# A vision block on eight cores: back-half chains rearranged, and the first feed-forward product as five single passes

**Profiler page.** The page is one execution under the profiler, slowest core; times in us unless marked ns, Lnnn a source line. Parts: engine busy times, 40 slices in busy tenths (PEclk is TensorE's granted clock), DMA queues, the critical chain, the costliest instruction groups (busy, mean ns, idle before and its releaser), DMA issues.

```text
span 92.7 us, 1835 instructions; the slowest of 8 cores (92.4 to 92.7 us)
## 1 busy us (share of the span) xinstructions
PE 87.3 (94%) x643; PEld 76.8 (83%) x643; DVE 47.6 (51%) x137; ACT 48.4 (52%) x163; POOL 27.2 (29%) x66
## 2 busy tenths in 40 slices
PE   5999999699999999999999999999999998999960
PEld 4887996399979989997999997979785985899940
DVE  0000368991998899971334667578486370320110
ACT  2200036797632999996814552855617279271500
POOL 7000022107300000000044949826527980500000
PEclk9999999999999999999999999999999999999998
DMA  1979999815799970000000000000000000001011
GB/s 17 295 155 270 254 230 224 186 49 91 139 275 240 237 251 11 0 0 0 0 0 0 7 0 0 0 0 0 11 0 0 0 0 7 0 0 37 0 37 25
DMA packets 3786, 7.07 MB, mean 76 GB/s; under 512 B 1001, under 2 KB 2257, under 8 KB 3778
## 3 DMA queue, kind: packets, MB, share of 16 engines
q1 hardware_dynamic: 3474, 6.69, 30.6%
q10 hardware_dynamic: 304, 0.27, 1.0%
HBM read 6.62 MB, written 0.34 MB: 75 GB/s over the span
## 4 chain that ended last, share of the span: by engine, by line
PE 71%; ACT 15%; DVE 9%; issue 1%; DVEq 0%
PE pair L964 11%; ACT logits L523 8%; PE pair L1263 7%; PE pair L1132 7%; PE pair L1275 7%; PE pair L1004 7%; PE pair L1119 3%; PE pair L1177 2%; PE pair L1170 2%; PE pair L1194 2%; PE pair L1246 2%; PE pair L1233 1%; PE pair L1057 1%; ACT L610 1%; PE pair L1002 1%
## 5 line engine op out<-in xcount | busy, mean ns | idle before, releaser
L964 PE MATMUL pair<-warm 128*32 128x128 f32 x58 | 10.3, 341 | 1.1 <-DVE warm L859 1.1
L964 PEld LDWEIGHTS pair<-warm 128*32 128x32 f32 x58 | 7.5, 139 | 2.9 <-DVE warm L859 1.0
L523 ACT ACTIVATE logits<-logits,neg_rowmax 111x111 f32<-111x111 f32 (+1 forms) x24 | 8.8, 371 | 1.5 <-DVE neg_rowmax L753 1.5
L1263 PE MATMUL pair<-qk,w_ff 96*128 96x111 f32 (+1 forms) x72 | 8.7, 275 | 0.0
L1263 PEld LDWEIGHTS pair<-qk,w_ff 96*128 96x128 f32 x72 | 8.5, 192 | 0.3 <-ACT qk L587 0.3
L1132 PE MATMUL pair<-w_o,ctx_t 96*111 96x192 f32 (+1 forms) x48 | 8.7, 326 | 0.0
L347 POOL TENSOR_SCALAR ve<-mv 111x1 f32<-111x1 f32 (+1 forms) x3 | 0.7, 219 | 24.4 <-DVE mv L698 24.4
L1132 PEld LDWEIGHTS pair<-w_o,ctx_t 96*111 96x111 f32 (+1 forms) x48 | 7.3, 165 | 0.2
L610 ACT ACTIVATE x_t<-pair,vecs 128x111 f32<-128x111 f32 (+1 forms) x18 | 4.8, 346 | 4.8 <-PE pair L1263 4.8
L1275 PE MATMUL pair<-w_ff,x_t 128*111 128x192 f32 (+1 forms) x36 | 6.5, 330 | 0.3 <-ACT x_t L610 0.3
L1004 PE MATMUL pair<-w_tok,x_t 128*111 128x192 f32 (+1 forms) x36 | 6.6, 328 | 0.0
(11 more groups left out here) (162 smaller groups left out, 217.8 us busy)
## 6 DMA issues: line engine op xcount, KB each, us to landing
w_ff<-in_w_ff SPq DMA_DIRECT2D x2, 576.0 KB, 10.5
w_qk_a<-in_w_qk_a SPq DMA_DIRECT2D x2, 384.0 KB, 11.1
w_back<-in_w_back SPq DMA_DIRECT2D x1, 720.0 KB, 8.8
w_tok<-in_w_tok SPq DMA_DIRECT2D x2, 288.0 KB, 4.6
w_o<-in_w_o SPq DMA_DIRECT2D x1, 576.0 KB, 6.1
w_v_a<-in_w_v_a SPq DMA_DIRECT2D x1, 384.0 KB, 9.4
w_qk_b<-in_w_qk_b SPq DMA_DIRECT2D x2, 192.0 KB, 11.0
x_t<-in_x_t SPq DMA_DIRECT2D x2, 166.5 KB, 4.2
```

The source lines that it names most:

```text
L523: act.activation(exp1[0:n, u, at], logits[0:n, u, at], ACT.Exp, bias=neg_rowmax[0:n, u, j:j + 1], accum_out=den1[0:n, u, j:j + 1]).then_in ...
L964: pe.matmul(out[0:32, 0:128], warm[:], warm[:].unsqueeze(1).broadcast_to([128, 4, 32]), start=True, stop=True)
L1263: mm = pe.matmul(ff1_out(g, m), w_ff1[:, k, m * 128:(m + 1) * 128], n3_t[:, g, k, 0:n], start=(k == 0), stop=(k == 1))
```

**Starting point.**

| | us |
|---|---|
| median of 3 runs | 95.22 (94.82 to 95.28) |
| the profiled execution | 94.63 |
| its span, slowest core | 92.7 |
| TensorE busy, products | 87.3 (94%) |
| VectorE, ScalarE, GpSimd busy | 47.6, 48.4, 27.2 |
| share of the chain of waits | TensorE 71%, ScalarE 15%, VectorE 9% |

**Computes.**

```python
h = concat(cls, patches @ W.T + b + pos)
n = ln(h)
q, k, v = (einsum('bse,hed->bhsd', n, w) for w in (w_q, w_k, w_v))   # 8 heads of 96
h = h + (softmax(q @ k.T * 96 ** -0.5 + rel_bias) @ v) @ w_o
n2 = ln(h)                       # outer LayerNorm, without gain
nn2 = ln(n2) * g1 + b1           # inner LayerNorm
scores = sigmoid(nn2 @ Wr + br)  # the 6 lowest of each image are routed
attn = attention(nn2; Wq, Wk, Wv, Wo)       # 12 heads of 16, for the routed rows
pooled = sum(scores / (sum(scores) + 1e-6) * nn2)
mix = (nn2 + scores * pooled) @ Wm + bm      # for the other rows
h3 = n2 + where(routed, attn, mix)
n3 = ln(h3) * g2 + b2
y = h3 + gelu(n3 @ W1 + bf1) @ W2 + bf2      # 192 -> 768 -> 192
out = h + y
```

**Modification.** It does these things. W1 comes as two tensors of 128 and 64 rows into the buffers of w_v, once these have been split; ScalarE rounds it and VectorE forms the remainders; n3 is turned to 128 partitions, rounded by ScalarE, its remainder formed by VectorE, and each 128-wide block of the product is five single passes. The gains and shifts of both back-half LayerNorms are applied ahead of the transposes, from rows (`ln_rows`); the additions of eps go from GpSimd to VectorE; the router's dot product goes from TensorE to VectorE; the mask of the second attention comes in through three more rows of its contraction (`EM`); ranks are used without being added first; `sel_t` and `attn2` are padded to 96 rows of zeros; the pooled sums need no gain. The lists of calls are reordered on all engines, in the front half too.

```diff
+            sp.dma_start(ln_rows[:], a["ln_rows"]).then_inc(ld_rows, 16)
+            sp.dma_start(k2_t[EC:], a["key_image"]).then_inc(ld_apart2, 16)
+            sp.dma_start(q2_heads[EC:], a["query_apart"]).then_inc(ld_apart2, 16)
...
-            sp.dma_start(w_ff1[:], a["w_ff1"]).then_inc(ld_ff1, 16)
+            sp.wait_ge(v_lo_ready, 1)
+            sp.wait_ge(v_both_ready, 1)
+            sp.dma_start(w_ff1_a[:], a["w_ff1_a"]).then_inc(ld_ff1_a, 16)
+            sp.dma_start(w_ff1_b[:], a["w_ff1_b"]).then_inc(ld_ff1_b, 16)
...
+            for x in (sel_t, attn2):
+                pool.memset(x[:], 0.0).then_inc(padded, 1)
             pool.wait_ge(padded, PADS)
+            for x in (n3_hi, n3_lo):
+                for k in range(2):
+                    pool.memset(x[:, k, :, GT:].bitcast(F32), 0.0).then_inc(padded, 1)
...
             def ln2(g):
-                pool.wait_ge(mv2_done, g + 1)
-
-                n = rows_of(g)
-                pool.tensor_scalar(ve2[0:n, g, 0:1], mv2[0:n, g, 1:2], EPS, None, ALU.add).then_inc(ve2_done, 1)
-                pool.tensor_scalar(ve2[0:n, g, 1:2], mv2[0:n, g, 1:2], 1.0 + EPS, EPS * EPS, ALU.mult, ALU.add).then_inc(ve2_done, 1)
-                pool.wait_ge(ve2_done, 2 * g + 2)
-                pool.tensor_tensor(rstd2[0:n, g], ve2[0:n, g], power[0:n], ALU.pow).then_inc(rstd2_done, 1)
+                pool.wait_ge(ve2_done, g + 1)
+                n = rows_of(g)
+                pool.tensor_tensor(rstd2[0:n, g, 1:2], ve2[0:n, g, 1:2], power[0:n, 0:1], ALU.pow).then_inc(rstd2_done, 1)
+                pool.tensor_tensor(rstd2[0:n, g, 0:1], ve2[0:n, g, 0:1], power[0:n, 0:1], ALU.pow).then_inc(rstd2_outer, 1)
...
-            def pool_sums(g):
-                pool.wait_ge(gathered, g + 1)
-                nb = rows_of(g) // TOK
-                wide = [EC, 2, nb]
-                sums = sums2[:, g, 0:2 * SELS].rearrange("p (k n) -> p k n", k=2)[:, :, 0:nb]
-                total = totals[:, g, 0:nb]
-                pool.wait_ge(totals_ready, g + 1)
-                pool.tensor_scalar(s_eps[:, g, 0:nb], total, 1e-6, None, ALU.add).then_inc(s_eps_done, 1)
-                pool.tensor_tensor(pool_b[:, g, :, 0:nb], total.unsqueeze(1).broadcast_to(wide), b1.unsqueeze(2).broadcast_to(wide), ALU.mult).then_inc(pool_b_done, 1)
-                pool.tensor_tensor(pool_g[:, g, :, 0:nb], sums, g1.unsqueeze(2).broadcast_to(wide), ALU.mult).then_inc(pool_g_done, 1)
-                pool.wait_ge(pool_b_done, g + 1)
-                pool.wait_ge(pool_g_done, g + 1)
-                pool.tensor_tensor(pool_sum[:, g, :, 0:nb], pool_g[:, g, :, 0:nb], pool_b[:, g, :, 0:nb], ALU.add).then_inc(pool_sum_done, 1)
...
             def pool_rows(g):
                 n = rows_of(g)
                 nb = n // TOK
                 wide, columns = [EC, 2, nb], [EC, 2, nb, TOK]
                 pool.wait_ge(s_inv_done, g + 1)
-                pool.wait_ge(pool_sum_done, g + 1)
-                pool.tensor_tensor(pooled[:, g, :, 0:nb], pool_sum[:, g, :, 0:nb], s_inv[:, g, 0:nb].unsqueeze(1).broadcast_to(wide), ALU.mult).then_inc(pooled_ready, 1)
+                pool.wait_ge(gathered, g + 1)
+                sums = sums2[:, g].rearrange("p (k n) -> p k n", k=2)[:, :, 0:nb]
+                pool.tensor_tensor(pooled[:, g, :, 0:nb], sums, s_inv[:, g, 0:nb].unsqueeze(1).broadcast_to(wide), ALU.mult).then_inc(pooled_ready, 1)
...
             def ln3(g):
-                pool.wait_ge(mv3_done, g + 1)
-                n = rows_of(g)
-                pool.tensor_scalar(ve3[0:n, g:g + 1], mv3[0:n, g, 1:2], EPS, None, ALU.add).then_inc(ve3_done, 1)
+                n = rows_of(g)
                 pool.wait_ge(ve3_done, g + 1)
                 pool.tensor_tensor(rstd3[0:n, g:g + 1], ve3[0:n, g:g + 1], power[0:n, 0:1], ALU.pow).then_inc(rstd3_done, 1)
...
-            def gain_n3(g):
+            def round_w_ff1():
+                act.wait_ge(v_done, G * QUADS)
+                act.wait_ge(ld_ff1_a, 16)
+                act.copy(w_ff1_hi[:], w_ff1_a[:]).then_inc(ff1_hi_ready, 1)
+                act.wait_ge(ld_ff1_b, 16)
+                act.copy(w_ff1_both[0:EB], w_ff1_b[:]).then_inc(ff1_hi_ready, 1)
+
+            def round_n3(g):
                 act.wait_ge(n3_turned, g + 1)
-                for k in range(2):
-                    n = rows_of(g)
-                    act.activation(n3_t[:, g, k, 0:n], x_bank(g, EC, 2 * GT + k * GT, n), ACT.Identity, bias=b2[:, k:k + 1],
-                                   scale=g2[:, k:k + 1]).then_inc(n3t_ready, 1)
+                n = rows_of(g)
+                act.copy(n3_hi[:, :, g, 0:n], x_bank(g, 128, 2 * GT, 2 * n).rearrange("p (k t) -> p k t", k=2)).then_inc(n3_hi_ready, 1)
...
             copy_qk(3)
             exponent(0, 0)
             copy_qk(4)
+            copy_qk(5)
             exponent(0, 1)
-            copy_qk(5)
+            copy_v(2, 0)
             exponent(0, 2)
-            copy_v(2, 0)
             copy_pt(0, 0)
+            exponent(1, 0)
+            copy_v(2, 1)
             copy_pt(0, 1)
-            copy_v(2, 1)
-            exponent(1, 0)
+            exponent(1, 1)
             copy_pt(0, 2)
             copy_ctx1(0, 0)
-            exponent(1, 1)
+            copy_pt(1, 0)
             copy_ctx1(0, 1)
             copy_ctx1(0, 2)
-            copy_pt(1, 0)
+            copy_ctx1(1, 0)
             copy_pt(1, 1)
-            copy_ctx1(1, 0)
+            round_w_ff1()
             exponent(1, 2)
+            wake()
...
             copy_pt(1, 2)
+            copy_n2(0)
+            exp_score(0)
             copy_ctx1(1, 2)
-            gain_n2(0)
...
+                if g == 0:
+                    dve.wait_ge(eps_ready, 4)
+                    dve.wait_ge(ld_rows, 16)
+                dve.wait_ge(mv2_done, g + 1)
+                dve.scalar_tensor_tensor(out=ve2[0:n, g], in0=eps_gain[0:n], scalar=mv2[0:n, g, 1:2], in1=eps_add[0:n], op0=ALU.mult, op1=ALU.add).then_inc(ve2_done, 1)
+                dve.scalar_tensor_tensor(out=centred[0:n, g], in0=h2[0:n, g], scalar=mv2[0:n, g, 0:1], in1=ln_rows[0:n, 0],
+                                         op0=ALU.subtract, op1=ALU.mult).then_inc(centred2_done, 1)
 
             def ln2(g):
                 dve.wait_ge(rstd2_done, g + 1)
-                standardise(g, nn2, h2, mv2, rstd2[0:rows_of(g), g, 1:2], nn2_ready)
+                dve.wait_ge(centred2_done, g + 1)
+                n = rows_of(g)
+                dve.scalar_tensor_tensor(out=nn2[0:n, g], in0=centred[0:n, g], scalar=rstd2[0:n, g, 1:2], in1=ln_rows[0:n, 1],
+                                         op0=ALU.mult, op1=ALU.add).then_inc(nn2_ready, 1)
+
+            def router(g):
+                dve.wait_ge(nn2_ready, g + 1)
+                n = rows_of(g)
+                dve.scalar_tensor_tensor(out=z_terms[0:n, g], in0=nn2[0:n, g], scalar=1.0, in1=ln_rows[0:n, 2], op0=ALU.mult, op1=ALU.mult,
+                                         accum_out=z[0:n, g:g + 1]).then_inc(z_done, 1)
...
                 dve.scalar_tensor_tensor(out=tied[0:n, g, 0:n], in0=row, scalar=own_score, in1=cst("lower", n)[:, 0:n],
-                                         op0=ALU.is_equal, op1=ALU.mult).then_inc(tied_done, 1)
+                                         op0=ALU.is_equal, op1=ALU.mult, accum_out=n_tied[0:n, g:g + 1]).then_inc(tied_done, 1)
                 dve.wait_ge(less_done, g + 1)
                 dve.wait_ge(tied_done, g + 1)
-                dve.tensor_tensor_reduce(out=junk[0:n, g, 0:n], in0=less[0:n, g, 0:n], in1=tied[0:n, g, 0:n], scale=1.0, scalar=0.0,
-                                         op0=ALU.add, op1=ALU.add, accum_out=rank[0:n, g:g + 1]).then_inc(rank_done, 1)
-                dve.wait_ge(rank_done, g + 1)
-                dve.tensor_scalar(sel[0:n, g, GB:], cst("slot", n), rank[0:n, g:g + 1], None, ALU.is_equal).then_inc(sel_ready, 1)
-                dve.tensor_scalar(unrouted[0:n, g:g + 1], rank[0:n, g:g + 1], float(SEL), None, ALU.is_ge).then_inc(unrouted_ready, 1)
+                dve.tensor_scalar(sel[0:n, g, GB:], cst("slot", n), n_less[0:n, g:g + 1], n_tied[0:n, g:g + 1], ALU.subtract, ALU.is_equal).then_inc(sel_ready, 1)
+                dve.tensor_scalar(unrouted[0:n, g:g + 1], n_less[0:n, g:g + 1], n_tied[0:n, g:g + 1], float(SEL), ALU.add, ALU.is_ge).then_inc(unrouted_ready, 1)
...
+                dve.wait_ge(mv3_done, g + 1)
+                dve.tensor_scalar(ve3[0:n, g:g + 1], mv3[0:n, g, 1:2], EPS, None, ALU.add).then_inc(ve3_done, 1)
+                dve.scalar_tensor_tensor(out=centred[0:n, g], in0=h3[0:n, g], scalar=mv3[0:n, g, 0:1], in1=ln_rows[0:n, 3],
+                                         op0=ALU.subtract, op1=ALU.mult).then_inc(centred3_done, 1)
 
             def ln3(g):
                 dve.wait_ge(rstd3_done, g + 1)
-                standardise(g, n3, h3, mv3, rstd3[0:rows_of(g), g:g + 1], n3_ready)
+                dve.wait_ge(centred3_done, g + 1)
+                n = rows_of(g)
```

(213 more changed lines are left out.)

158 lines of the change are left out of this document (79 added, 79 removed).

**Predicted.** TensorE was taken to set the time, so its work and real idle time count: 1.7 + 0.5 - 0.9 - 0.3 - 0.3 - 1.0 - 0.5 = -0.8 us, giving 94.4 us, range 91.2 to 96.6.

**Effect.** Slower: a run takes 3.2% more time than it did.

The changed kernel takes 98.16 us (98.02 to 101.26, four executions) against 95.12 us of the kernel before: ratio 1.0325, interval 1.0294 to 1.0355. It is 3.0 us slower, above the forecast's range of 91.2 to 96.6. Medians are over all executions of a kernel and ratios over those in the fast state, which leaves out the one of 101.26 us here (one core at a granted clock of 0.965). The profiled execution took 98.20 us, its cores' spans 94.7 to 96.4 us at a granted clock of 0.993 to 1.000.

The account below looks back on a forecast made before the run.

Parts of the forecast that it names:

- The step on TensorE's passes: First feed-forward matrix: loading 128 weight columns sets the pace; 90 passes at 0.110 us, 9.9 against 8.2 us, 1.7 us lost.
- the head: Start of the kernel: fillers move from between the first token products to after the last, weight split sooner; 1.0 us gained.
- loads that hold the head: Rival: the head is held by its loads; about 96.7 us; no chance of its own, slower by over 0.5% had 0.26.
- The small terms: Terms besides W1 passes and head: router 0.9, mask 0.3, scatter 0.3, shorter chains 0.5 gained; two more fillers 0.5 lost.
- router: Router's products leave TensorE, 0.30 us a group of tokens; 0.9 us gained.
- mask: The mask's product leaves TensorE, 0.10 us a group of tokens; 0.3 us gained.
- fillers: Two more fillers on TensorE, four records at 0.77 / 6 us; 0.5 us added.
- scatter: The scatter with full rows may save some 0.3 us.
- the shorter chains: Shorter LayerNorm, score and gain chains: little more gained, as fillers already stood in most of those waits; 0.5 us.
- The strongest way to the other side: Split passes stay near 0.14 us, or loads hold the head; about 96.7 us; slower by over 0.5% had 0.26.

**Why the prediction was wrong.**

The forecast was 94.4 us with 0.57 for faster; measured were 98.16 us against 95.12 us before. The main cause of the loss is the split of the first feed-forward matrix, W1: with that product and what prepares it put back to plain fp32, in halves of 96 rows, and everything else of the change kept, the kernel took 94.93 us, so the split costs 3.2 us. The runs take the whole change apart in three steps:

| us | forecast | measured | measured as |
|---|---|---|---|
| split of W1 | +1.7 | +3.2 | 98.16 against 94.93 |
| new order of the front half | -1.0 | +1.0 | 94.93 against 93.97, both with plain W1 |
| all the rest | -1.5 | -1.0 | 93.97 against 95.01, the kernel before |
| sum | -0.8 | +3.2 | in direct comparison +3.0 |

The step on TensorE's passes was right, in mechanism and nearly in size. It said that loading 128 weight columns sets the pace, that the load of rounded weights costs the same, and that 90 passes at 0.110 us lose 1.7 us against 72 plain records (a record is one product instruction in the trace). Measured were 0.11 us a pass on 112 columns and on 74, loads of 192 ns as of the plain weights, and 1.9 us less (96.26 for 98.16 us) when one pass in five, 18 in all, was left out. The forecast took 8.2 us for the 72 plain records; two groups at its 2.86 us and one at 2.63 us would make 8.35, but the first group's records ran faster, 12 in 1.34 us, which gives the 8.2. The Trainium skill, "TensorE: Matmul & The Clock Gate", section "LDWEIGHTS (loading the stationary operand)", says that a load's time goes with its columns and not with its rows, and gives columns / 1.2 ns, an estimate of 107 ns for 128. The trace's pace of 0.11 us agrees, while one load is recorded with 192 ns, as loads overlap one another in the trace. The pace did not go by the columns alone where the contraction alternated between 128 and 64 rows: the same 128 columns then took 0.20 us a record.

The first step that failed is a term that the sum left out: what making the split costs the other engines. The prediction counted the split only on TensorE. VectorE now forms two remainders of W1, 0.95 and 1.23 us, and one of n3 for each group, in a stretch in which the chain of waits runs on VectorE for almost 12 us. With the two remainders of W1 left out the ratio to the kernel before fell from 1.0325 to 1.0194, about 1.2 us, and the stages tell the same: 0.55 us less up to the first W1 product and 0.65 us less behind it. From the first W1 product to the end the kernel took 22.0 us with 90 split passes, 20.1 us with 72 and 19.25 us with 72 plain records. Of the 0.85 us between the last two, 0.65 is what the remainders of W1 cost there, if the runs add up. The splits of n3 and the second writing of it are the likely rest, 0.2 us; no run took them alone. So the 3.2 us are, added up, 1.9 for the passes, 1.2 for the remainders of W1 and little else.

The second is the head, put at a gain of 1.0 us. Taking the fillers from between the token products does let the values begin up to 1.0 us sooner, on the cores whose loads are there (16.6 us for 17.6); in the median of the cores it was 0.45 us (17.15 for 17.6). In the profiled execution one of the two slowest cores began them at 18.1 us, because the second group's tokens arrived 10.9 us into the run; the time is that of the slowest core, and for it the gain was none. The prediction named loads that hold the head as a way to the other side, and not as part of the likeliest case. The arrival varies: with plain W1 and the same head all cores began at 16.5 to 17.4 us. Why it varies more than in the kernel before (17.4 to 17.7 us) was not tried.

The third is the front order's middle, which the prediction gave no term. The stretch from the first values product to the end of the first attention's projections grew from 35.7 to 36.5 us. With plain W1, going back to the old order took the kernel from 94.93 to 93.97 us and this stretch from 36.4 to 35.3 us. One part of it is seen: ScalarE now rounds a query and key matrix ahead of the last copy of h and of the copy of the relative bias, so a late load of that matrix holds both. On one of the two slowest cores of the changed kernel (96.4 us) ScalarE waited 1.0 us for the load and TensorE 0.6 us for h. The bias is copied at 18.2 to 19.8 us for 16.1 to 16.5, and its way through memory and back then takes 6.6 us (3.47 and 3.15); on the slowest core of the run with plain W1 TensorE waited 0.6 us for it. What costs the other cores their 1.1 us was not taken apart. Beside the split product the same step back lost 0.7 us (98.83 us), since the old order puts ScalarE's rounding of W1, 0.83 and 0.73 us, ahead of the last softmax. So the two changes hang together: the split costs 3.2 us in the new order and 4.9 us in the old one (98.83 against 93.97 us), and the new order gains only beside the split.

The small terms: router, mask, fillers, scatter and the shorter chains were to give 1.5 us together (0.9 + 0.3 + 0.3 + 0.5 - 0.5). All of the changes without the split and without the new front order gave 1.0 us (93.97 against 95.01 us), so they were mis-sized by a third. The stages show where: the stretch of the first attention got 0.4 us shorter (35.7 to 35.3 us), where one of the router's products had stood, the stretch from there to the first W1 product 0.4 us longer (18.8 to 19.2 us) and the feed-forward 1.2 us shorter (20.45 to 19.25). But 1.04 us of the third group's second attention moved from behind the first W1 product to ahead of it. With the same work on each side the stretch before the mark got 0.6 us shorter and the one behind it 0.2 us. In the kernel before, the second matrix's first products waited on ScalarE, whose load of its Gelu table stands on the chain for 1.28 us; with plain W1 and the old front order the chain stays on TensorE from 71.2 to 88.8 us. What that gave was not measured by itself, and a filler of 0.55 us was put into the same stretch. The scatter with full rows saved nothing: 0.48 us on the chain for the third group with 96 rows, 0.47 with 18. As each of the other terms stands in both totals, they were not measured one by one.

The strongest way to the other side, passes that stay at 0.14 us, did not happen. Its price was also off: 90 passes at 0.14 instead of 0.110 us add 2.7 us and make 97.1 us, where the prediction had 96.7 us for this or a held head. The time came from right passes together with what stood around them.

**What to carry to other kernels.**

Before a plain fp32 product is split into single passes, count the weight loads on each side: where a load of 128 columns already sets the pace, as here with 74 to 112 columns of tokens, five passes for four records lose. Whether the split pays on a wider moving operand, on which a pass took 0.14 us for 296 columns, no run here tested. Then count who makes the remainders and whether that engine is on the chain in that stretch. A change of order that hides new work should be judged with and without that work, since here its sign turned. And when stages are compared between two orders, look for work that moved across the mark.

**What the runs showed of the hardware that was not expected.**

Plain products whose contraction alternated between 128 and 64 rows took 0.20 us a record (0.185 on 74 columns), against 0.11 us when both were 96 rows: the same 128 weight columns, the same number of records, and nearly all else of the two kernels equal. From the first W1 product to the end the stage took 25.1 us on a core at full clock (72.3 to 97.4 us) for 19.25 us. The loads show it. A product has two loads, and the two of one product overlap in either kernel (0.29 to 0.30 us together). But the loads of the next product start 0.40 us after those of this one, when its products have run for the most part, where with 96 rows they start after 0.22 us (the trace of the core at full clock, start, length, what):

```profile
80.05 0.29 PEld L1290 LDWEIGHTS pair<-n_plain,w_v_b 64*128 64x128 f32 x2
80.05 0.47 PE L1290 MATMUL pair<-n_plain,w_v_b 64*128 64x112 f32 x2
...
80.45 0.30 PEld L1289 LDWEIGHTS pair<-n_plain,w_v_a 128*128 128x128 f32 x2
80.45 0.47 PE L1289 MATMUL pair<-n_plain,w_v_a 128*128 128x112 f32 x2
```

The 128-row product is as slow as the 64-row one, which speaks for the change of rows and not for the 64 rows by themselves; this is argued and not shown, as only the two together were run.

In the same program the granted clock of five cores was 0.947 to 0.950 in the mean, and in each of its six executions four to seven cores were at 0.951 or less; the lowest elsewhere here was 0.965, on one core of one execution. On core 0 it was 1.00 up to 83 us, 0.77 from 83 to 86 us and 0.50, the level of 1.2 GHz, from 86 to 94 us. TensorE was recorded busy without a gap from 72.5 us on, with these spaced-out records. Core 7 did the same work and stayed at 1.00, so what brings the fall about is open.
